# Feed-forward maxima read from PSUM, offset products first, and the key and context-value projections dealt out anew over later waits

## The diff under test

The first product's maxima are taken by DVE from PSUM, before ACT's relu, and ACT waits for them (`f1_max`); scale and bias are applied to the four maxima afterwards. The offset products of the second linear become four of 512 columns, issued ahead of the quantised blocks. The row add to x moves behind the quantisation; the mean image's scaling moves ahead to a wait of the first attention round. Keys 13 to 15 follow the second product on PE, and `key_low` of 12 to 15 follow the rotary on DVE. Value chunks: 6, 5 and 5 in the three stretches (before 8, 3 and 5). Of the middle five, the first stands in the wait for `sa_o`; of the last five, three stand ahead of `rows_to_features(3)` and two behind the query products, and none is left in the long attention.

```diff
-        KEYS_IN_FF = ((10, 4), (11, 6), (12, 0), (13, 1), (14, 2), (15, 3))
-        VALUES = (tuple((c, c % 4) for c in range(8)),
-                  tuple((c, 4 + (c - 8) % 3) for c in range(8, 11)),
-                  tuple((c, 5 + c % 2) for c in range(11, NCH)))
+        KEYS_IN_FF = ((10, 6), (11, 4), (12, 0), (13, 1), (14, 2), (15, 3))
+        VALUES = (tuple((c, (6, 4, 5)[c % 3]) for c in range(6)),
+                  tuple((c, (5, 4, 6)[c % 3]) for c in range(6, 11)),
+                  tuple((c, 4 + c % 2) for c in range(11, NCH)))
...
-        VALUE_STEPS = [(b, r) for b in range(3) for r in range(1, R)][:len(VALUES[2])]
+        VALUES_AHEAD = 3
...
             for fc in range(FC):
-                act.wait_ge(s["f1_ps"], fc + 1)
...
-            for c, bank in KEYS_IN_FF[:2]:
-                key_high(c, bank)
+            key_high(*KEYS_IN_FF[0])
             act.wait_ge(s["f2_scale"], 1)
             for fc in (1, 3):
+                act.wait_ge(s["f1_ev"], fc + 1)
                 affine(wt[:, fc, :], work[:, fc, :], scale=s1(M_INV + 6), bias=s1(M_MAG)).then_inc(s["f2_qa"], 1)
-            for c, bank in KEYS_IN_FF[2:]:
+            for c, bank in KEYS_IN_FF[1:]:
                 key_high(c, bank)
...
+                if k == 0:
+                    context_values(1, 0)
...
-            context_values(1)
+            for step in range(1, len(VALUES[1])):
+                context_values(1, step)
...
             nc.scalar.activation(s1(M_EXP0), s1(M_Z4), ACT.Exp)
+            for step in range(VALUES_AHEAD):
+                context_values(2, step)
...
             last_heads(2)
             last_heads(3)
-
+            for step in range(VALUES_AHEAD, len(VALUES[2])):
+                context_values(2, step)
...
-                if (b, r) in VALUE_STEPS:
-                    context_values(2, VALUE_STEPS.index((b, r)))
                 i = n - LAG_T
...
+                else:
+                    link(V.tensor_scalar(avgq[:, :], avg[:, :], 1.0 / P, None, ALU.mult))
+                    V.tensor_reduce(s1(M_V + 1), avgq[:, :], AX, ALU.max, apply_absolute_value=True)
...
-            V.tensor_reduce(s1(M_V), fused[:, :, :].rearrange("p t d -> p (t d)"), AX, ALU.max, apply_absolute_value=True)
-            link(V.tensor_scalar(avgq[:, :], avg[:, :], 1.0 / P, None, ALU.mult))
...
+            link(V.tensor_reduce(s1(M_V), fused[:, :, :].rearrange("p t d -> p (t d)"), AX, ALU.max,
+                                 apply_absolute_value=True))
             link(global_scale(5, 2, M_WS + 5))
-            V.tensor_scalar(avgq[:, :], avgq[:, :], s1(M_INV + 5), ROUND, ALU.mult, ALU.add)
...
+            V.tensor_scalar(tmp[:, :, :], fused[:, :, :], s1(M_INV + 5), ROUND, ALU.mult, ALU.add)
+            link(V.tensor_scalar(avgq[:, :], avgq[:, :], s1(M_INV + 5), ROUND, ALU.mult, ALU.add))
+            V.tensor_scalar(qb[:, :, :], tmp[:, :, :], ROUND, None, ALU.subtract)
+            V.tensor_scalar(avgb[:, :], avgq[:, :], ROUND, None, ALU.subtract).then_inc(s["f1_in"], 1)
+            for c, bank in ((5, 1),) + KEYS_AFTER_ROUND[1][:3]:
                 key_low(c, bank)
-            V.tensor_tensor(x[:, :, :], x[:, :, :], row(R_F2).unsqueeze(1).broadcast_to([128, T, D]), ALU.add)
...
             for fc in range(FC):
-                dve.wait_ge(s["f1_ev"], fc + 1)
-                last = V.tensor_reduce(s1(M_V + fc), work[:, fc, :], AX, ALU.max)
-            link(last)
-            global_scale(6, FC, M_WS + 6).then_inc(s["f2_scale"], 1)
+                dve.wait_ge(s["f1_ps"], fc + 1)
+                V.tensor_reduce(s1(M_V + fc), PS[:, fc, :], AX, ALU.max).then_inc(s["f1_max"], 1)
+            dve.wait_ge(s["f1_max"], FC)
+            link(V.scalar_tensor_tensor(s1(M_V, FC), s1(M_V, FC), s1(M_SC + 5), col(K_F1, FC), ALU.mult, ALU.add))
+            link(V.tensor_reduce(s1(M_V + 18), s1(M_V, FC), AX, ALU.max))
+            V.tensor_scalar(diag[:, :], ident, s1(M_V + 18), 0.0, ALU.mult, ALU.max).then_inc(s["gm_diag"], 1)
+            key_low(*KEYS_AFTER_ROUND[1][3])
...
+            maximum_of(6)
+            scales_of(6, M_WS + 6).then_inc(s["f2_scale"], 1)
             dve.wait_ge(s["f2_scale"], 1)
             for fc in (0, 2):
+                dve.wait_ge(s["f1_ev"], fc + 1)
                 V.tensor_scalar(wt[:, fc, :], work[:, fc, :], s1(M_INV + 6), MAGIC, ALU.mult, ALU.add)\
                     .then_inc(s["f2_qd"], 1)
-            for c, bank in KEYS_IN_FF:
+            link(V.tensor_tensor(x[:, :, :], x[:, :, :], row(R_F2).unsqueeze(1).broadcast_to([128, T, D]), ALU.add))
+            for c, bank in KEYS_IN_FF[:2]:
                 key_low(c, bank)
...
+            for c, bank in KEYS_IN_FF[2:]:
+                key_low(c, bank)
...
+            keys(*KEYS_IN_FF[0])
             pe.wait_ge(s["kp_l"], 9)
-            for c, bank in KEYS_IN_FF[:2]:
-                keys(c, bank)
+            keys(*KEYS_IN_FF[1])
             spread_max()
-            for n, (c, bank) in enumerate(KEYS_IN_FF[2:]):
-                pe.wait_ge(s["f1_ev"], n + 1)
-                keys(c, bank)
+            pe.wait_ge(s["f1_ev"], 1)
+            keys(*KEYS_IN_FF[2])
+            pe.wait_ge(s["kp_l"], 10)
+            for fc in range(FC):
+                mm(PS[:, 5, :], noff[:, :], TW("f2")[:, tile(fc)].unsqueeze(1).broadcast_to([128, T, 128]), start=(fc == 0),
+                   stop=False, skip_group_check=True)
             pe.wait_ge(s["f2_qd"], 2)
             pe.wait_ge(s["f2_qa"], 2)
             wt16 = w1[:, FF + 2048:FF + 4096].bitcast(f16).rearrange("p (r n two) -> p r n two", r=4, two=2)[:, :, :, 0]
             for t in range(T):
                 for fc in range(FC):
-                    w = TW("f2")[:, tile(fc)]
-                    mm(PS[:, 5, tile(t)], wt16[:, fc, tile(t)], w, start=(fc == 0), stop=False)
-                    last = mm(PS[:, 5, tile(t)], noff[:, :], w, start=False, stop=(fc == FC - 1))
+                    last = mm(PS[:, 5, tile(t)], wt16[:, fc, tile(t)], TW("f2")[:, tile(fc)], start=False,
+                              stop=(fc == FC - 1), skip_group_check=True)
...
+            for n, (c, bank) in enumerate(KEYS_IN_FF[3:]):
+                pe.wait_ge(s["f1_ev"], n + 2)
+                keys(c, bank)
...
-                    if part == 0 and c < 4:
-                        pe.wait_ge(s["kp_l"], 13 + c)
-                    elif n >= (4, 3, 2)[part]:
-                        pe.wait_ge(s["vp_ev"], c - (3, 2, 1)[part])
+                    if part == 0 and n < 2:
+                        pe.wait_ge(s["kp_l"], 11 + n)
+                    elif part == 0 and n == 2:
+                        pe.wait_ge(s["x_up"], 1)
+                    elif n >= (3, 3, 2)[part]:
+                        pe.wait_ge(s["vp_ev"], c - (2, 2, 1)[part])
...
-                if k == 0:
-                    pe.wait_ge(s["vp_ev"], len(VALUES[0]))
...
                 last.then_inc(s["sa_pv"], 1)
+                if k == 0:
+                    context_values(1, 0)
...
+            pe.wait_ge(s["vp_ev"], len(VALUES[0]))
+            pe.wait_ge(s["kp_l"], NCH)
             self_attention(0)
-            context_values(1)
+            for step in range(1, len(VALUES[1])):
+                context_values(1, step)
 
...
+            for step in range(VALUES_AHEAD):
+                context_values(2, step)
             rows_to_features(3, xn)
             pe.wait_ge(s["xt_ev"], 3)
             for r in range(R):
                 mm(PS[:, r, :], wa[:, A_WQR + 128 * r:A_WQR + 128 * r + 128], xT[:, :]).then_inc(s["lq_ps"], 1)
+            for step in range(VALUES_AHEAD, len(VALUES[2])):
+                context_values(2, step)
...
-                    if (b, r) in VALUE_STEPS:
-                        context_values(2, VALUE_STEPS.index((b, r)))
```

8 lines of the change are left out of this document (2 added, 6 removed).

## What the kernel has to compute

```
x = x + fusion(layernorm(x), ctx)         # quantised linears; two short cross attentions; feed-forward
x = x + grouped_attention(layernorm(x))   # rotary first
x = x + gated_ffn(layernorm(x))           # 8 expert corrections mixed into W1 and W2
x = x + cross_attention(layernorm(x), ctx)  # 16 heads, 512 context rows: k = ctx Wk, v = ctx Wv
x = x + causal_attention(layernorm(x))
x = x + fft_linear(layernorm(x))

bitnet_linear(x, W, b):
    i_scale = max(max|x|, 1e-8) / 127     # ONE scale for the whole tensor
    qx = clip(round(x / i_scale), -128, 127)
    return (qx @ ternary(W).T) * (w_scale * i_scale) + b
feed-forward of fusion:
    h = relu(bitnet_linear(concat(fused, avg_img), W_f1, b_f1))
    out = bitnet_linear(h, W_f2, b_f2)
```

## The kernel as it stood

| | us |
|---|---|
| median of 3 runs | 340.75 |
| lowest and highest | 339.51, 340.79 |
| the profiled execution, its own time | 340.16 |
| its span | 338.3 |
| PE busy | 269.9 (80%) |
| DVE busy | 233.5 (69%) |
| ACT busy | 172.0 (51%) |
| POOL busy | 50.7 (15%) |

### Profiler output for the unedited kernel

One profiled execution on the slowest core, in us unless ns is written; L12 is line 12 of the kernel. 1 busy time (PEld: TensorE's weight loads), 2 busy tenths in 40 slices (PEclk: granted clock), 3 DMA queues, 4 the chain that ended last, 5 costly groups with the idle time before them and its releaser, 6 DMA issues.

```text
span 338.3 us, 7625 instructions
## 1 busy us (share of the span) xinstructions
PE 269.9 (80%) x3085; PEld 163.6 (48%) x3086; DVE 233.5 (69%) x585; ACT 172.0 (51%) x316; POOL 50.7 (15%) x175
## 2 busy tenths in 40 slices
PE   0148686878787999599999999479999999949854
PEld 0113323435343778474445555237567676735742
DVE  4799999986979967349753444577778787275734
ACT  2578896875547554431012000075988888802520
POOL 3115030710000020020002000201322322120002
PEclk9999999899999999779999999987999999976965
DMA  6992000000003999691000000000000000000001
GB/s 169 225 345 100 1 2 0 1 3 2 2 2 77 212 216 241 164 408 43 4 0 0 2 0 0 0 5 0 2 4 4 2 4 4 6 2 0 2 2 31
DMA packets 6315, 19.34 MB, mean 57 GB/s; under 512 B 1157, under 2 KB 2693, under 8 KB 5253
## 3 DMA queue, kind: packets, MB, share of 16 engines
q1 hardware_dynamic: 6277, 18.82, 20.7%
HBM read 12.07 MB, written 0.26 MB: 36 GB/s over the span
## 4 chain that ended last, share of the span: by engine, by line
PE 54%; DVE 27%; ACT 8%; DMA 3%; issue 3%; POOL 3%; SPq 1%; DVEq 0%; ACTq 0%; POOLq 0%
PE PS L1129 50%; DVE sm L763 6%; DMA cx<-ctx_in 3%; DVE sm L700 2%; DVE yq L772 2%; DVE big L821 2%; DVE w L923 2%; DVE sm L922 1%; ACT sa L418 1%; POOL yq L349 1%; DVE yq L830 1%; PE PS L1336 1%; PE PS L1257 1%; ACT yq L418 1%; PE PS L1142 1%
## 5 line engine op out<-in xcount | busy, mean ns | idle before, releaser
L1077 DVE TENSOR_REDUCE sm<-PS 128x1 f32<-128x512 f32 x64 | 42.6, 687 | 14.3 <-PE PS L1129 14.1
L325 POOL TENSOR_TENSOR rstd<-veps,mhalf 128x1 f32<-128x1 f32 x24 | 12.6, 549 | 142.0 <-DVE veps L635 142.0
L1129 PE MATMUL PS<-sa,w 128*32 128x36 f32 (+1 forms) x320 | 30.8, 280 | 2.4 <-ACT w L553 2.4
L600 ACT ACTIVATE yq<-PS,sm 128x512 f32<-128x512 f32 x44 | 29.0, 685 | 5.6 <-PE PS L1129 5.2
L1129 PE MATMUL PS<-yq 128*128 128x384 f32 x96 | 31.1, 486 | 0.0
L530 ACT COPY xT<-PS 128x512 f32<-128x512 f32 x5 | 2.9, 588 | 49.5 <-PE PS L1336 49.5
L418 ACT ACTIVATE big<-PS,cols,sm 128x512 f32<-128x512 f32 (+1 forms) x32 | 26.9, 890 | 1.4 <-PE PS L1129 1.3
L1129 PE MATMUL PS<-big,yq 96*128 96x512 f16 x64 | 24.7, 391 | 2.6 <-ACT yq L418 2.6
L1129 PE MATMUL PS<-yq,big 99*128 99x128 f16 x256 | 24.7, 218 | 1.5 <-ACT yq L604 0.7
L1129 PEld LDWEIGHTS PS<-yq 128*128 128x128 f32 x96 | 18.2, 190 | 12.9 <-issue 0.5
L1129 PEld LDWEIGHTS PS<-yq,big 99*128 99x128 f16 x256 | 18.4, 97 | 11.2 <-issue 3.8
(11 more groups left out here) (253 smaller groups left out, 557.5 us busy)
## 6 DMA issues: line engine op xcount, KB each, us to landing
big<-yq SPq DMA_DIRECT2D x24, 256.0 KB, 5.1
...
```

Source lines behind the costliest of these rows:

```text
L325: pool.tensor_tensor(rstd[:, t:t + 1], veps[:, t:t + 1], mhalf[:, t:t + 1], ALU.pow)\
L600: nc.scalar.activation(pt(i), PS[:, ST_BANK[i % 2], :], ACT.Exp, scale=s1(M_ES))\
L1077: V.tensor_reduce(s1(M_MX + i % 8), PS[:, S_BANK[i % 3], :], AX, ALU.max, negate=True)\
L1129: return nc.tensor.matmul(o, lhsT, rhs, start=start, stop=stop, **kw)
```

## Expected

PE bounds the long attention; elsewhere the kernel changes hands between stages and PE's clock falls in waits. Gains 1.65 + 1.6 + 1.8 = 5.05 from the profiled 340.16 give 335.1, by the median 335.7; forecast 335.5, range 334.2 to 336.9.

## On the chip

Run time went down by 1.1%.

The changed kernel takes 335.91 us (median of 17 runs, 334.92 to 341.09); the kernel before took 340.66 beside it (17 runs, 338.67 to 341.9). The ratio is 0.9888 with a 95% interval of 0.9866 to 0.9910: 3.8 us faster, 3.1 to 4.6. The medians alone differ by 4.75. The profiled execution of the changed kernel took 337.13 us, its span is 335.3, and PE's mean granted clock is 0.924, lower than the 0.94 before. So that one execution is 1.2 us above its median.

A forecast was written before the change was run, and what follows sets the result against it.

The forecast's parts named there:

- the 5.05 of the sum: Whole kernel: the three predicted gains, 1.65, 1.6 and 1.8 us, added together.
- Feed-forward: Feed-forward: x_up starts 2.85 us earlier, moved work comes back, queries start 1.65 us earlier; bounds 1.3 and 2.0.
- End of `self_attention(0)`: From `sa_o` to layer norm 2's transposes: a chunk in the wait keeps PE's clock high, gaining 1.6 us.
- The loss that I priced for a low clock: End of `self_attention(0)`: clock low throughout, fourth chunk on the path, gain turns into a loss of 1.6 us.
- the 150.6: End of `self_attention(0)`: time in us, less the 1.65, at which the stage was said to end at a low clock.
- Entry to the long attention: Entry to the long attention: three value chunks fill PE's idle time, transposed scores come earlier; net gain 1.8 us.
- With the high clock, two products take 0.99: Queries of the long attention: at the high clock the first query reaches ACT 1.0 to 1.1 us earlier.
- the queries run at 0.50 as before: 1.1 less: Queries of the long attention: clock stays low, 336.6 us; one case of a filling failing, chance 0.21 for either.
- the 3.1: Entry to the long attention: `transposed_scores(0)` comes 3.1 us before 236.37, ahead of the clock's cost.
- The cost of the clock in the fill: Fill of the long attention: clock at 0.50 for three to six us costs about 1.3 us (0.7 to 2.5).
- the clock stays high in the fill too: Fill of the long attention: rival in which 1.3 us comes back, 333.5 to 334.2 us; chance 0.11.
- The case of a slower kernel: Dense long attention starts and stays at 0.50, each us costs 0.5; 16 us of it gives 342.5; chance 0.03.

The follow-up runs named there:

- e4: Kernel before plus four unread products in the wait for `sa_o`, nothing else changed: 338.75 us, ratio 0.9943 to the kernel before.
- e3: Changed kernel with no chunk in the wait for `sa_o`, all five middle value chunks behind the projection: 338.61 us, ratio 0.9949 to the kernel before.
- e2: Changed kernel with the last five value chunks back in the first steps of the long attention: 336.57 us, ratio 0.9885 to the kernel before.
- e6: Changed kernel plus three unread products behind the transposes of layer norm 3: 336.03 us, ratio 0.9872 to the kernel before.
- e7: Changed kernel plus unread products behind the first eight scores and behind the transposes of layer norm 3: 332.35 us, ratio 0.9749 to the kernel before.
- e1: Changed kernel with the feed-forward of the kernel before, only the new dealing of value chunks left: 338.27 us, ratio 0.9916 to the kernel before.
- e5: Changed kernel plus unread products behind the first eight scores of the long attention: 336.28 us, ratio 0.9872 to the kernel before.
- e9: e7 plus unread products in waits of the last two layer norms and the last self-attention: 330.09 us, ratio 0.9703 to the kernel before.
- e11: e9 with 15 unread products for 6 in the third context layer, and one between transposes of the last three layer norms: 330.74 us, ratio 0.9717.
- e12: e11 with the five late chunks back in the long attention's first steps and unread products in their place: 332.17 us, ratio 0.9764.
- e10: e4 plus unread products ahead of and behind the transposes of layer norm 3 and behind the first scores: 337.34 us, ratio 0.9907.

## Review

### Why the prediction was right, and which step of it was wrong

335.5 was forecast, 335.91 measured. The forecast was for three gains, 1.65, 1.6 and 1.8. The runs give 2.1, 1.6 and nothing, 3.7 together, which is the 3.8 of the ratio. So two terms of three came, and that the time came within 0.4 us is in part luck: the 5.05 of the sum stands beside a difference of 4.75 in the medians, of which the paired runs confirm 3.8. With 3.8 off the 340.75 of before it would have been 336.9, the upper end of the forecast's range. That range, 334.2 to 336.9, doesn't come out as stated either: only two terms had bounds, and these give 334.6 to 337.1 around 335.5.

**Feed-forward: right, a size off.** The term was 1.65 us with 2.0 as its upper bound; it measures 2.14 (24.90 to 22.76), and 1.97 to the first query product (24.92 before, 22.95 after, from the same start). Every step is there. DVE has no wait ahead of the copy of xT but four `key_low`, which take the 2.72 that was counted. From the maximum over `fused` to x_up it is 13.74 us, before it was 16.92: 3.18 earlier, where 2.85 was counted. The four maxima from PSUM take 2.47, as much as the 2.46 from SBUF, where I had 2.63 from the long attention's row. The quantisation so starts 10.89 behind the maximum over `fused`, where 11.16 was counted, and from there to x_up it is 2.85, where 2.9 was. What comes back is 1.04 (3.18 - 2.14), where 1.2 was counted. SP's second half of the key copies took 13.44 from 123.98 on and ended at 137.42, and the dense stage is 69.19 against 69.17: the expert weights aren't late.

**End of `self_attention(0)`: right in size and mechanism.** Predicted 1.6 from a clock that stays high, measured 1.61 at a clock of 1.00; the projection takes 1.16, a little over half of its 2.07. e4 gets 1.57 by the clock alone, and e3 shows what stood on the other side: without the chunk in the wait the stage takes 3.75 longer. The loss that I priced for a low clock, 1.6 more than before, doesn't follow from my own numbers: the 150.6 is where the chunks end, the transposes come behind it, and it should have been at least the 1.8 of the fourth chunk. No run has that case; e3 has 2.14 (11.76 - 9.62) with two chunks more behind the projection than before.

**Entry to the long attention: this step failed.** The prediction put it: "Net 3.1 - 1.3 = **1.8 us**". In the profile it is a loss of 0.76 (87.37 to 88.13), and in the times it is nothing (e2). Both of its numbers were wrong.

- "With the high clock, two products take 0.99": the three chunks filled the wait as planned, begun at 211.25 with no delay by the flag's load, and PE was busy 2.89 us of 2.89. But in this execution the clock fell at 216.2, over the last of the four transposes, between which PE had waited some 0.2 us each. The first query reached ACT 4.68 us behind the first transpose, as before (4.66). It was one of my rivals ("the queries run at 0.50 as before: 1.1 less"). Where the clock did hold, in e3, e6 and e7, entry is 14.72 to 14.94, and the 3.1 that I had worked out, 17.89 - 3.1 = 14.8, came. So the 3.1 is the right price of an entry at the high clock, and filling the wait ahead of the transposes doesn't secure it: with the three chunks there it fell in the changed kernel, e1, e5 and e9.
- The cost of the clock in the fill: "about **1.3 us** (0.7 to 2.5)" for three to six us at 0.50. It was 10.2 us at 0.50 and 2.59 us (72.07 - 69.48), 0.1 above my upper bound; 10.2 stood in three of the traces with an empty fill (changed, e1, e6), and 13.7 in e3. I had taken the length from three falls that happened to end early.
- What lay behind both: I compared the new dealing at the high clock with the old one at the low. At least half of the 3.1 was the old chunks running at 0.50 in the fill (3.40 us of it) and the queries at 0.50, neither of which belongs to where the chunks stand. At the high clock the late dealing is worth 1.4 at most (e11 and e12, e7 and e10), 0.3 to 0.7 by the estimate above, not 3.1. What is left of the mechanism is that PE is free when the maxima come (0.15 us behind POOL in e11, 1.79 in e12), and the price is that an emptied fill lets the clock fall: 1.83 gained at the entry and 2.59 lost behind it in the profiled execution, and nothing left in the times.

**The other rivals.** That the clock stays high in the fill too had the price of 1.3 us; nothing in the change could do it, and with unread products there and at the queries it is worth 3.2 (88.13 to 84.89). The case of a slower kernel, a dense attention that starts at 0.50 and stays there, wanted 12.7 us at 0.50 to break even. In the changed kernel 10.2 came, and in e3 even 13.7. But the 0.5 us lost for each was too high: 10.2 cost 2.59 in long and 13.7 cost 2.79 (72.27 - 69.48), so 12.7 wouldn't have eaten the gains.
